# Token norm carried in the gates, tokens repeated by TensorE and ScalarE, gates in row tiles

### What is the reference?

```python
x = x + conv(ln_c(x))       # instance norm, q/k/v, attention in 8x8 windows, 4 heads, projection
t = to_tokens(x)            # (8, 4096, 32)
t = t + ffn(ln_t(t))
# ln_t(v) = (v - mean) / sqrt(var + 1e-5) over the 32 channels of a token
def ffn(x, router_w, router_b, expert_w, expert_b):      # E = 8 experts, K = 2, D = C = 32
    router_probs = softmax(x @ router_w + router_b, axis=-1)
    top_p, top_i = top_k(router_probs, 2)
    top_p = top_p / sum(top_p, axis=-1, keepdims=True)
    expert_out = einsum('bnd,edc->bnec', x, expert_w) + expert_b
    gathered = take_along_axis(expert_out, top_i[..., None], axis=2)
    return einsum('bnk,bnkc->bnc', top_p, gathered)
```

### Which lines change?

The tokens are centred but no longer divided by their deviation. The router works on the centred tokens; the deviation of each token multiplies the router bias, its reciprocal (taken after a transpose, on 64 numbers for a partition instead of 512) multiplies the logit gap and the two probabilities. The gates for the expert bias are multiplied with the deviation to undo this. The spreads, the reciprocals over 128x512 and the normalising products of the second norm go. Gate steps are 30 instead of 26.

The repeats are made by a matmul per image, in a row tile of 32 partitions, that centres and repeats in one (`centre_rep`), and a ScalarE copy from PSUM. The gates are laid out so that each image has a row tile of 32 partitions, with one DMA for a chunk instead of three. VectorE multiplies image 1 alone and images 2 and 3 together. The stores are issued by SyncE instead of GpSimd, and the mixture is unrolled.

```diff
-            def repeat_tokens(at, pair):
-                for b in range(IMG if pair == 0 else IMG - POOL_IMAGES):
-                    for e in range(IMG):
-                        sp.dma_start(x_rep[32 * e:32 * e + 32, pair, b, :, :].rearrange("p j n -> p (j n)"),
-                                     t_norm[32 * b:32 * b + 32, bass.ds(at, 2 * CHUNK)]).then_inc(x_rep_in[pair], 16)
...
+            def move_gates(quad):
+                sp.wait_ge(gate_step, quad * GATE_OPS + (GATE_OPS - 1 + ONE))
+                for j in range(QUAD):
+                    at = (quad % 2 * QUAD + j) * CHUNK
+                    sp.dma_start(gate_rows[:, at:at + CHUNK],
+                                 gate_parts[32 * j:32 * j + 32, :, :]).then_inc(gates_in[j], 16)
...
+            pe.wait_ge(regroup_ready, 2)
+            nc.tensor.matmul(bank[7][:, 0:2 * P], regroup[:, :], sel_sum[:, :],
+                             start=True, stop=True).then_inc(gate_sel_ps, 1)
...
+            def router(quad):
+                pe.wait_ge(ln2["squared"], quad * QUAD + (QUAD + XC))
+                for j in range(QUAD):
+                    at = (quad * QUAD + j) * CHUNK
+                    last = nc.tensor.matmul(bank[SHARED][32 * j:32 * j + 32, :], const["c_router"][:, 0, 0:C],
+                                            centred[:, at:at + CHUNK], start=True, stop=True)
+                last.then_inc(logits_ps, 1)
+
+            def replicate(c, images, first_bank):
+                for b in images:
+                    rows = slice(32 * b, 32 * b + 32)
+                    last = nc.tensor.matmul(bank[first_bank + b - images[0]][:, :], centre_rep[rows, :],
+                                            act_all[rows, c * CHUNK:c * CHUNK + CHUNK], start=True, stop=True)
+                last.then_inc(rep_ps, 1)
+
+            def gate_pair(c, eh, pair):
+                if pair == 0:
+                    wait_past(pe, gate_copied, c * 2 + eh)
+                    wait_past(pe, scaled_done, c * 4 + (2 * eh - 1))
+                else:
+                    wait_past(pe, scaled_done, c * 4 + 2 * eh)
+                at = c % (2 * QUAD) * CHUNK
+                for b in (2 * pair, 2 * pair + 1):
+                    rows = slice(32 * b, 32 * b + 32)
+                    last = nc.tensor.matmul(bank[2 + b][:, :], gate_sel[rows, eh * P:eh * P + P],
+                                            gate_rows[rows, at:at + CHUNK], start=True, stop=True)
+                last.then_inc(gate_ps, 1)
...
+            def side(c, eh):
+                quad, h = c // QUAD + 2, c % QUAD * 2 + eh
+                ahead = c + REP_FIRST
+                if ahead < CHUNKS:
+                    pe.wait_ge(rep_done, ahead * IMG + 2 * eh)
+                    if quad < QUADS:
+                        if 1 <= h <= 4:
+                            pe.wait_ge(ln2["squared"], quad * QUAD + (h + XC))
+                        elif h == 5:
+                            pe.wait_ge(ln2["std_ready"], quad + (1 + ONE))
+                        elif h == 6:
+                            pe.wait_ge(raw_done, quad + 1)
+                    replicate(ahead, (2 * eh, 2 * eh + 1), 0)
+
+            def side_norm(c, eh):
+                quad, h = c // QUAD + 2, c % QUAD * 2 + eh
+                if quad < QUADS and h < 6:
+                    pe.wait_ge(rep_done, (c + REP_FIRST) * IMG + (2 * eh + 1))
+                    if h < QUAD:
+                        centre(pe, ln2, quad, h, tokens, banks=(SHARED,))
+                    elif h == 4:
+                        variances(pe, ln2, quad, at=SHARED)
+                    else:
+                        router(quad)
...
+            for c in range(CHUNKS):
+                for eh in range(2):
+                    if eh == 0:
+                        pe.wait_ge(gates_in[c % QUAD], c // QUAD * 16 + 16)
+                    gate_pair(c, eh, 0)
+                    gate_pair(c, eh, 1)
+                    side(c, eh)
+                    if eh == 1:
+                        experts(c, 0)
                     else:
+                        if c >= 1:
+                            experts(c - 1, 1)
+                        bias(c)
+                    side_norm(c, eh)
+            experts(CHUNKS - 1, 1)
...
+            def keep_tokens(c, images, first_bank):
+                act.wait_ge(rep_ps, c + 1 if c < REP_FIRST else c * 2 + (images[0] // 2 + 1 - REP_FIRST))
+                wait_past(act, y_step, (c - SLOTS) * 2 + 2)
+                for b in images:
+                    nc.scalar.activation(x_rep[:, c % SLOTS, b, :], bank[first_bank + b - images[0]][:, :], ACT.Copy
+                                         ).then_inc(rep_done, 1)
...
             def gates(quad, n):
                 dve.wait_ge(gate_step, quad * GATE_OPS + (n + ONE))
+                if n == 0:
+                    dve.wait_ge(ln2["std_ready"], quad + (1 + ONE))
+                    one = v.transpose(g_a, std_two[:, quad % 2, :])
+                elif n == 1:
+                    one = v.reciprocal(small[:, rden, :], g(g_a)[:, :, 0])
+                elif n == 2:
+                    dve.wait_ge(raw_done, quad + 1)
+                    one = v.scalar_tensor_tensor(out=logit, in0=std_two[:, quad % 2, :], scalar=const["c_rb"][:, 0:1],
+                                                 in1=raw_logits[:, :], op0=ALU.mult, op1=ALU.add)
...
+            SLOT_STEPS = ((0, 1), (2, 3), (4, 5), (7, 8), (9, 10), (11, 12, 13), (), (15, 16),
+                          (17, 18, 19, 20), (21,), (), (23, 24), (), (), (), ())
...
+            for c in range(CHUNKS):
+                dve.wait_ge(rep_done, c * IMG + IMG)
+                for eh in range(2):
+                    wait_past(dve, y_step, c * 2 + eh - 1)
+                    dve.wait_ge(gate_ps, c * 4 + (2 * eh + 1))
+                    nc.vector.tensor_tensor(scaled[eh][:, 1, :], x_rep[:, c % SLOTS, 1, :], bank[3][:, :],
+                                            ALU.mult).then_inc(scaled_done, 1)
+                    steps(c, 2 * eh)
+                    dve.wait_ge(gate_ps, c * 4 + (2 * eh + 2))
+                    nc.vector.tensor_tensor(scaled[eh][:, 2:4, :], x_rep[:, c % SLOTS, 2:4, :], psum[:, 4:6, :],
+                                            ALU.mult).then_inc(scaled_done, 1)
+                    if eh == 0 and c >= 1:
+                        combine(c - 1)
+                    steps(c, 2 * eh + 1)
+            combine(CHUNKS - 1)
```

More of the change, by code:

```diff
@@ L160, in metaformer_block @@
         gates_in = [sem(f"gates_in{j}") for j in range(QUAD)]
-        x_rep_in = [sem(f"x_rep_in{u}") for u in range(2)]
-        x_rep_pool = sem("x_rep_pool")
+        rep_ps = sem("rep_ps")
+        rep_done = sem("rep_done")
+        raw_done = sem("raw_done")
+        regroup_ready = sem("regroup_ready")
+        gate_sel_ps = sem("gate_sel_ps")
+        gate_sel_ready = sem("gate_sel_ready")
         gate_ps = sem("gate_ps")
@@ L168, in metaformer_block, with wait_past @@
         summed = sem("summed")
[L169 to L181, removed]
+        stored = [sem(f"stored{u}") for u in range(2)]
+        XC, NORMED, X2, TURNED, EXP, ONE = 2, 4, 3, 2, 2, 1
+        GATE_OPS = 30
+        ACT_STEPS = (25, 27)
+        POOL_STEPS = (6, 14, 22, 26, 28, 29)
+        REP_FIRST = 2
+        def wait_past(engine, s, n):
+            if n > 0:
+                engine.wait_ge(s, n)
         def wide(k):
@@ L237, in _ @@
+            sp.wait_ge(filled, 4)
+            move_gates(0)
+            for c in range(CHUNKS):
+                if c % QUAD == QUAD - 1 and c + 1 < CHUNKS:
+                    move_gates(c // QUAD + 1)
+                sp.wait_ge(summed, c + 1)
+                sp.dma_start(out_v[:, c // BANDS, c % BANDS, :], out_sb[:, c % 2, :]).then_inc(stored[c % 2], 16)
+            for u in range(2):
+                sp.wait_ge(stored[u], CHUNKS // 2 * 16)
         @block.gpsimd
         def _(pool):
-            pool.sem_inc(out_free, OUT)
@@ L284, in store @@
[L284 to L302, removed]
+            def scale(c, eh):
+                if eh == 0:
+                    pool.wait_ge(rep_done, c * IMG + IMG)
+                pool.wait_ge(gate_copied, c * 2 + (eh + 1))
+                wait_past(pool, y_step, c * 2 + eh - 1)
+                pool.tensor_tensor(scaled[eh][:, 0, :], x_rep[:, c % SLOTS, 0, :], gate_copy[eh][:, :],
+                                   ALU.mult).then_inc(pool_scaled, 1)
@@ L315, in gate_products @@
                 one.then_inc(gate_step, 1)
[L317 to L340, removed]
@@ new lines, in _ @@
+            gate_products(0, GATE_OPS - 1)
+            for c in range(CHUNKS):
+                quad, j = c // QUAD, c % QUAD
+                for eh in range(2):
+                    more, h = quad + 1 < QUADS, 2 * j + eh
+                    if more and h in (3, 5):
+                        gate_products(quad + 1, {3: 14, 5: 22}[h])
+                    scale(c, eh)
+                    if more and h in (1, 6, 7):
```

(177 more changed lines are left out.)

308 lines of the change are left out of this document (105 added, 203 removed).

### What did one profiled run look like?

The page is one execution under the profiler, slowest core; times in us unless marked ns, Lnnn a source line. Parts: engine busy times, 40 slices in busy tenths (PEclk is TensorE's granted clock), DMA queues, the critical chain, the costliest instruction groups (busy, mean ns, idle before and its releaser), DMA issues.

```text
span 485.9 us, 12718 instructions
## 1 busy us (share of the span) xinstructions
PE 403.0 (83%) x4872; PEld 208.7 (43%) x4882; DVE 378.6 (78%) x496; ACT 242.5 (50%) x409; POOL 121.5 (25%) x167
## 2 busy tenths in 40 slices
PE   4786789999999999999999988469698678657764
PEld 1232346566666666666666543124244233111210
DVE  0389579999999999999999875976796887787643
ACT  3653367767777676677767670615313603112110
POOL 6830001011101110110111010004335445646532
PEclk9999779999999999999999998869799999979888
DMA  8400000000000000000000001931155727638551
GB/s 312 179 0 1 2 1 3 1 1 0 0 0 0 0 0 1 0 0 0 0 0 0 1 1 28 206 80 40 49 125 143 178 59 187 161 79 213 135 140 45
DMA packets 10900, 28.79 MB, mean 59 GB/s; under 512 B 3200, under 2 KB 4736, under 8 KB 10496
## 3 DMA queue, kind: packets, MB, share of 16 engines
q1 hardware_dynamic: 8400, 20.46, 16.6%
q0 software_dynamic: 2048, 6.29, 4.2%
q10 hardware_dynamic: 432, 1.77, 0.9%
HBM read 5.96 MB, written 4.19 MB: 21 GB/s over the span
## 4 chain that ended last, share of the span: by engine, by line
PE 46%; DVE 28%; issue 10%; SPq 5%; ACT 5%; DMA 2%; DVEq 1%; POOL 1%; ACTq 0%; POOLq 0%
PE psum L490 7%; DVE neg_max L959 7%; PE psum L352 5%; PE psum L507 5%; PE psum L477 4%; PE psum L372 4%; DVE window_work L962 4%; SPq L215 4%; PE psum L461 4%; PE psum L631 4%; PE psum L515 3%; PE psum L623 3%; PE psum L601 3%; DVE rstd L394 3%; DVE o_tok L970 2%
## 5 line engine op out<-in xcount | busy, mean ns | idle before, releaser
L263 POOL TENSOR_TENSOR o_norm<-o_tok,o_rden 128x128 f32<-128x128 f32 x64 | 24.6, 406 | 250.0 <-DVE o_rden L972 250.0
L759 ACT ACTIVATE probs<-psum 128x512 f32<-128x512 f32 x128 | 74.4, 594 | 25.1 <-PE psum L490 24.4
L962 DVE TENSOR_TENSOR window_work<-psum,neg_max 128x1024 f32<-128x1024 f32 x64 | 78.4, 1225 | 7.2
L959 DVE TENSOR_REDUCE neg_max<-psum 128x16 f32<-128x1024 f32 x64 | 77.0, 1203 | 7.4 <-PE psum L477 6.8
L490 PE MATMUL psum<-weights_sb,window_work 128*128 128x128 f32 x512 | 82.1, 283 | 0.5 <-ACT probs L759 0.4
L490 PEld LDWEIGHTS psum<-weights_sb,window_work 128*128 128x128 f32 x512 | 58.3, 142 | 43.1 <-issue 25.7
L507 PE MATMUL psum<-probs,v_cols 128*32 128x64 f32 x2048 | 55.5, 226 | 0.3 <-DVE o_tok L970 0.3
L623 PE MATMUL psum<-gate_rows,gate_sel_sb 128*128 128x512 bf16 (+1 forms) x118 | 42.2, 404 | 15.6 <-DVE probs L1100 6.9
L1100 DVE TENSOR_TENSOR window_work<-stage,psum 128x512 f32<-128x512 f32 x48 | 31.7, 677 | 19.8 <-PE psum L623 14.4
L507 PEld LDWEIGHTS psum<-probs,v_cols 128*32 128x32 f32 x2048 | 34.7, 109 | 23.6 <-issue 20.4
L743 ACT ACTIVATE stage<-k_sb,weights_sb 128x512 f32<-128x512 f32 x64 | 44.3, 723 | 0.0
(11 more groups left out here) (99 smaller groups left out, 619.6 us busy)
## 6 DMA issues: line engine op xcount, KB each, us to landing
stage<-x_win SPq DMA_DIRECT2D x112, 128.0 KB, 2.4
out<-out_sb POOLq DMA_DIRECT2D x16, 256.0 KB, 2.5
stage<-in_x SPq DMA_DIRECT2D x3, 1024.0 KB, 14.1
stage<-x_win POOLq DMA_DIRECT2D x16, 128.0 KB, 3.4
gate_rows<-gate_parts SPq DMA_DIRECT2D x48, 32.0 KB, 1.8
stage<-in_x SPq DMA_DIRECT2D x2, 512.0 KB, 6.0
weights_sb<-weights ACTq DMA_DIRECT2D x1, 875.5 KB, 10.0
gate_f<-gate_sel ACTq DMA_DIRECT2D x1, 512.0 KB, 13.3
```

What stands on the lines that cost most here:

```text
L263: last = pool.tensor_tensor(o_norm[:, hf, :, p * 16:p * 16 + 16].rearrange("p g (b d) -> p g b d", b=2), t[:, p * 8:p * 8 + 8, :].rearrang ...
L759: nc.scalar.activation(probs[:, w % 4, :], bank[TURN_BANKS[w % 2]][:, :], ACT.Exp).then_inc(exp_done, 1)
L959: nc.vector.tensor_reduce(m_t, t, AX.X, ALU.max, negate=True).then_inc(max_done, 1)
L962: nc.vector.tensor_tensor(shifted_unit[:, unit % 2, :, :, :], t, m_t.unsqueeze(3).to_broadcast([P, IMG, HEADS, TOK]), ALU.add).then_inc(sh ...
```

### How fast was the old version?

| | before |
|---|---|
| median of 3 runs | 486.77 us |
| the profiled execution: its time, its span | 487.76 us, 485.9 us |
| TensorE busy over the span | 403.0 us (83%) |
| VectorE busy | 378.6 us (78%) |
| ScalarE busy | 242.5 us (50%) |
| GpSimd busy | 121.5 us (25%) |
| token repeats by DMA | 128 issues of 128 KB |
| end of attention to first gate spread | 290 to 330.5 us |
| third quad, 411 to 450 us: TensorE, VectorE | 24.1 us, 29.7 us |

### What was predicted before the run?

VectorE and TensorE work plus handovers bound the first two quads, the repeat-issuing queue the last, a serial line the start. 486.8 - 11 (last quad) - 9 (other quads) - 13 (start) + 7 (late gates, setup) = about 461 us, range 444 to 478.

### What happened to the run time?

The kernel now needs 3.9% less time.

The changed kernel takes 467.15 us (median of four, 465.63 to 467.93) against 485.99 us (median of four with the new run of the kernel before, 484.35 to 488.21): ratio 0.9612, 95% interval 0.959 to 0.9635. That is 18.9 us less; forecast were 461 us and a gain of 26.

What follows compares the result with a forecast made beforehand.

Steps and rivals of the forecast that it cites:

- The start: Before the expert part: two reciprocals (6.6 us) and about 7 us of spreads and router products leave the line, 13 us less.
- the setup: A cost of the changed kernel, counted once against the gains: 1 us.
- The last quad with the tail: Last quad of the expert part: without the queue issuing token repeats it falls from 36.0 to about 25 us, 11 us less.
- The late gates: Start of each of three quads: a late gate handover costs back 2 us, three times.
- The work of the first three quads: Expert part: TensorE loses spreads and most of the router, gains repeats; VectorE gains little; 3 us less per quad, 9 us.
- the products of two images in one instruction: VectorE in the expert part: about 1.22 us against 0.68 for one image, taking 1.1 us off a quad.
- The shared bank: Slower case: repeat, ScalarE copy, centring and squares chain longer than a half chunk's VectorE work, 12 slots at 1.5 us more.
- The row tiles overlap: Repeats on TensorE: eight pairs at about 1 us each if row tiles overlap like the expert product's column tiles.
- The way to a slower kernel: Repeats' row tiles run one after another, 28 pairs at 1 us more; with the shared-bank chain 46 us, about 507 us; slower 0.05.

### Why was the prediction right, and where it was off?

**The main cause.** The change gains 18.9 us (485.99 to 467.15 us; 22.1 us between the two profiled executions) in two places. The expert part starts 12.1 us earlier, at 318.4 instead of 330.5 us, because the norm no longer stands in VectorE's line ahead of the first gates. And from its start to the end it takes 145.4 us instead of 155.4, because the tokens of the last quad (the last four of the 16 chunks) no longer wait for 128 repeats by DMA that are issued one by one, 112 of them by SyncE. That was worth about 9 us. A tail (from the end of the last sum to the end of the span) shorter by 3.2 us comes on top, and late gates take part of it all back.

**The start: forecast 13 us less 1 for the setup, measured 12.1.** The prediction named the line of reciprocals over 128x512, spreads, products, router and gate steps, and took 6.6 us of it for two reciprocals. With just those two put back into the changed kernel, results unused, it took 473.05 us instead of 467.15. The first gate spread (TensorE's product that lays the gates over the partitions, with which the expert part begins) moved by 7.0 us, 1.5 of them from an attention that ended later in that execution. So the reciprocals are about half of the 12.1 us. The other half is argued from the two traces: the first transpose of logits stands at 304.34 us before and at 296.05 after, 8.3 us earlier, and one reciprocal is 3.3 of these, which leaves about 5 us for spreads, products and a router that waited for normalised tokens.

**The last quad with the tail: forecast 11 us less, measured about 12.** Cut at the ends of sums, 36.2 us became 23.8. The prediction took the stretch from 450 us to the end, and read the long row of repeat issues in the chain as what held it. With three quarters of the repeats left out of the kernel before, and nothing else changed, its last quad fell from 30.5 to 21.5 us and its time from 485.2 to 476.56 us. The first three quads stayed within 1 us: there the same issuing is hidden. So 9 us are the queue's. The tail's 3.2 us were not named in the forecast. The new queue of the stores isn't their reason: with the last store put back on GpSimd, the tail grew by 0.7 us and the time went to 468.4 us, with an interval of the ratio that holds the old one (0.9593 to 0.9717 against 0.9612). What the kernel before does in its last 3 us is open.

**The late gates: forecast 2 us at each of three quad starts, 6 us in all; measured about 12.** This is the step that failed. The prediction had the right wait with the wrong size, and left the clock out of it. The last gate step stands behind a token product in GpSimd's order, 2.6 us of DMA follow, and TensorE works 1.08 us in 5.00 and then runs 6 us at a granted clock of 0.50 (1.2 GHz). The Trainium skill, TensorE: Matmul & The Clock Gate, Part 1, treats a throttled clock as the state that idling returns to. The rows before and behind this wait agree. With the last gate steps one half chunk (512 tokens, four of the experts) earlier, and the same work, the kernel took 455.44 us, 11.7 us less. At the start of quad 2 the first gate spread came 2.9 us earlier, and it and the three groups of products behind it took 3.3 us instead of 6.2. How the rest of the 11.7 us divides between wait and clock is not told apart, and one slow stretch, before quad 4, stayed.

**The work of the first three quads: forecast 9 us less.** With the gates early the expert part took 134.0 us, 21.4 less than before. Taking off the queue's 9 and the tail's 3.2, an estimate of about 9 is left for the other work. The number fits, but partly by luck: the prediction set 3 us for each quad without adding them up, and it read VectorE's 31.8 us of a stretch that holds only the first quad as the load of the first two. One part that it named was tested, and it paid little: the products of two images in one instruction, forecast at 1.22 us each and measured at 1.20 to 1.21. Made one by one, 4.4 us more work for VectorE, the kernel took 466.64 us against 467.15, and the profiled expert part grew by about 1 us. VectorE had idle time to hold them. That was measured with the gates late; with the gates early TensorE waits 10.3 us for VectorE's products over the expert part instead of 4.9, and there no run tells what they are worth. Late gates and the work together were forecast to give 3 us over these quads. Measured was between 4.1 us less and 2.4 more, by where the quads are cut.

**The shared bank: named only as a way to a slower time.** One PSUM bank serves repeats, centring and squares in turn, 4.45 us from repeat to repeat while the norm is woven in. Without ScalarE's copy of the centred tokens, eight times 0.60 us or 4.8 us, the kernel took 461.26 us, 5.9 us less by the medians and 4.9 by the ratios to the kernel before; the first two quads gave 5.1. A copy was paid in full on an engine that is busy for only 22.3 of 39.5 us there. No run has this together with the earlier gates.

**The row tiles overlap, as forecast.** A pair of repeats, four instructions in two row tiles, takes 1.13 us at full clock, as long as a single product over 128 partitions and 512 columns (two instructions, 1.13 us at 327.21 us); the prediction said about 1. The way to a slower kernel, tiles one after another, didn't come about.

### What carries over to other kernels?

Before crediting removed work, ask what the chain in that stage runs through: here 4.4 us more work for VectorE cost about 1 us at most, while a 0.60 us copy on ScalarE, made eight times, and gate steps half a chunk too late cost all of their time and more. A handover between stages must be early enough for the producer's queue order and the transfer, and a wait of TensorE costs more than its length when it lowers the clock. A serial row of small DMA issues can be hidden in three quads of four and cost 9 us in the last, where less other work covers it. And before quads of two kernels are compared, see whether the same work lies between the cuts.

### What was not expected of the hardware?

- After 5.00 us with TensorE busy for 1.08 us, its granted clock was 0.50 over the next 6.00 us, from 357.9 us on, and the same after 1.17 of 5.00 us at 399.0 us; an expert product took 1.86 us there against 1.00 us.
- ScalarE's copies out of the shared bank, 0.60 us each, showed in the time one for one: eight removed, 4.8 us, gave 5.9 us by the medians and 4.9 by the ratios.
- SyncE took 0.53 to 0.60 us to issue most of its 128 KB repeats, 28 of them and 12 moves of gates in 28.4 us, longer than the last quad needed (21.5 us) once three quarters of the repeats were left out.
- The last store landed 2.3 us after its issue from GpSimd in the kernel before and 2.0 us from SyncE in the changed one, so most of the 3.2 us between the tails lies outside it.
